# Eleven tables for all samples, 64 gathers, and a new order of work in a DLRM tower

### What does this kernel compute?

```python
# 512 samples, ids (512, 27), 27 tables of 128 columns; tables of 1000, 1250, 12500 or 125000 rows
e = jnp.stack([tbl_0[ids[:, 0]], tbl_1[ids[:, 1]], ..., tbl_26[ids[:, 26]]], axis=1)   # (512, 27, 128)
dot_products = jnp.einsum('bnd,bmd->bnm', e, e)
r, c = np.tril_indices(27, k=-1)
z = dot_products[:, c, r]                                   # 351 pairs for each sample
h = jnp.concatenate([z, dense_ctx], axis=1)                 # dense_ctx (512, 16)
h = jnp.maximum(h @ W_top1 + b_top1, 0.0)                   # (367, 512)
h = jnp.maximum(h @ W_top2 + b_top2, 0.0)                   # (512, 256)
y = h @ W_top3                                              # (256, 1)
```

### Which lines change?

Table 3 is no longer found but gathered, and table 0 is found for all samples where it was found for the last 384. Each tile then has 16 gathers (before: 17 for the first and 15 for each other), 64 in all. `ORDER` and `PACE` are new. The seven warming matmuls on the identity become five on a cleared tile, and the wait for the identity moves behind them. VectorE's first comparison is split: the first chunk alone, then the rest.

```diff
 FOUND = [(1, 0, 8), (2, 0, 8), (8, 0, 8), (12, 0, 8), (15, 0, 8), (17, 0, 8), (18, 0, 8), (22, 0, 8), (23, 0,
-         8), (25, 0, 8), (0, 128, 10), (3, 128, 10)]
+         8), (25, 0, 8), (0, 0, 10)]
...
-WARM_SECOND = 2
+WARM_SECOND = 0
...
-find 0 0, find 0 1, find 1 0, find 1 1, turn 0 0, find 2 0, find 2 1, find 3 0, find 3 1, find 4 0
-turn 0 1, find 4 1, turn 0 2, find 5 0, turn 0 3, find 5 1, turn 0 4, find 6 0, find 6 1, find 7 0
-find 7 1, turn 1 0, find 8 0, find 8 1, find 9 0, turn 1 1, find 9 1, find 10 0, turn 1 2, turn 1 3
-find 10 1, gram 0 0, gram 0 1, find 11 0, gram 0 2, gram 0 3, find 11 1, turn 2 0, turn 2 1, gram 1 0
-gram 1 1, gram 1 2, pairs 0 0, pairs 0 1, turn 2 2, pairs 0 2, gram 1 3, turn 2 3, l1 0 0, l1 0 1
-l1 0 2, l1 0 3, l1 0 4, gram 2 0, gram 2 1, gram 2 2, pairs 1 0, turn 3 0, pairs 1 1, pairs 1 2
-l2 0 0, l2 0 1, gram 2 3, l3 0, l1 1 0, turn 3 1, l1 1 1, l1 1 2, l1 1 3, l1 1 4, l2 1 0, pairs 2 0
-l2 1 1, pairs 2 1, pairs 2 2, turn 3 2, l3 1, l1 2 0, turn 3 3, l1 2 1, gram 3 0, gram 3 1, l1 2 2
-l1 2 3, l1 2 4, gram 3 2, gram 3 3, l2 2 0, l2 2 1, pairs 3 0, pairs 3 1, l3 2, pairs 3 2, l1 3 0
-l1 3 1, l1 3 2, l1 3 3, l1 3 4, l2 3 0, l2 3 1, l3 3
+find 0 0, find 0 1, find 1 0, find 1 1, turn 0 0, turn 0 1, find 2 0, find 2 1, find 3 0, find 3 1
+turn 0 2, find 4 0, turn 0 3, find 4 1, find 5 0, find 5 1, find 6 0, find 6 1, find 7 0, find 7 1
+find 8 0, turn 1 0, find 8 1, find 9 0, turn 1 1, find 9 1, turn 1 2, find 10 0, turn 1 3, turn 2 0
+find 10 1, turn 2 1, gram 0 0, gram 0 1, gram 0 2, turn 2 2, gram 0 3, gram 1 0, pairs 0 0, pairs 0 1
+pairs 0 2, gram 1 1, gram 1 2, l1 0 0, l1 0 1, l1 0 2, l1 0 3, gram 1 3, l1 0 4, l2 0 0, turn 2 3
+pairs 1 0, l2 0 1, pairs 1 1, gram 2 0, gram 2 1, l3 0, pairs 1 2, l1 1 0, gram 2 2, gram 2 3, l1 1 1
+l1 1 2, l1 1 3, l1 1 4, pairs 2 0, pairs 2 1, l2 1 0, l2 1 1, turn 3 0, pairs 2 2, turn 3 1, turn 3 2
+l3 1, l1 2 0, l1 2 1, l1 2 2, turn 3 3, l1 2 3, l1 2 4, gram 3 0, l2 2 0, l2 2 1, gram 3 1, gram 3 2
+gram 3 3, l3 2, pairs 3 0, pairs 3 1, pairs 3 2, l1 3 0, l1 3 1, l1 3 2, l1 3 3, l1 3 4, l2 3 0
+l2 3 1, l3 3
...
-8 marks_used 1, 10 marks_used 3, 12 marks_used 6, 14 marks_used 8, 16 marks_used 10, 18 marks_used 13
-20 marks_used 15, 22 marks_used 18, 24 marks_used 20, 26 turned 4, 28 marks_used 25, 30 marks_used 27
-32 marks_used 30, 34 turned 6, 36 marks_used 35, 38 marks_used 38, 40 turned 9, 42 gram_part 2
-44 gram_part 3, 46 marks_used 50, 48 gram_part 5, 50 products 2, 52 l1_done 1, 54 gram_part 7, 56 paired 6
-58 products 3, 60 l1_done 7
+8 marks_used 1, 10 marks_used 4, 12 marks_used 6, 14 marks_used 8, 16 marks_used 10, 18 marks_used 13
+20 marks_used 15, 22 marks_used 17, 24 marks_used 20, 26 marks_used 22, 28 marks_used 25, 30 marks_used 27
+32 marks_used 30, 34 marks_used 33, 36 marks_used 35, 38 marks_used 38, 40 marks_used 40, 42 marks_used 44
+44 gram_part 1, 46 gram_part 3, 48 products 1, 50 gram_part 5, 52 l1_done 2, 54 l1_done 4, 56 paired 5
+58 paired 6, 60 l1_done 5, 62 paired 8
...
+            nc.gpsimd.memset(still[:, :], 0.0).then_inc(still_ready, 1)
             nc.gpsimd.memset(ident[:, :], 0.0).then_inc(ident_zero, 1)
...
-                    nc.tensor.matmul(bank[:, 0:P], ident[:, :], ident[:, :], start=True, stop=True)
-
-            pe.wait_ge(ident_ready, 1)
+                    nc.tensor.matmul(bank[:, 0:P], still[:, :], still[:, :], start=True, stop=True)
+
+            pe.wait_ge(still_ready, 1)
             warm(WARM_FIRST, ring[:, 0, :])
...
+            pe.wait_ge(ident_ready, 1)
             pe.wait_ge(gram_cleared, 1)
...
+                        elif unit == UNITS[0]:
+                            pe.wait_ge(first_marked, 1)
...
+                            if unit == UNITS[0] and c == c0 + 1:
+                                pe.wait_ge(marked, 1)
...
+                if u == 0:
+                    nc.vector.tensor_tensor(mark_of(unit, 0), ids_ps[0:TP, 0, 0:n],
+                                            row_no[CHUNKS[j]][0:TP, 0:1].to_broadcast([TP, n]),
+                                            ALU.is_equal).then_inc(first_marked, 1)
+                    c0 = 1
```

More of the change, by code:

```diff
@@ L273, in build @@
         ident = sb("ident", [P, P])
+        still = sb("still", [P, P])
         ring = pb("ring", [P, RING_BANKS, BANK])
@@ L287, in build @@
         dense_in = sem("dense_in")
+        still_ready = sem("still_ready")
         ident_zero = sem("ident_zero")
@@ L299, in build @@
         spread = sem("spread")
+        first_marked = sem("first_marked")
         marked = sem("marked")
@@ L407, in _ @@
                         pool.wait_ge(marks_used, value)
-                    if of == "turned":
-                        pool.wait_ge(turned, value)
                     if of == "l1_done":
@@ L633, in mark @@
                     dve.wait_ge(marks_used, u - MARK_BUFS + 1)
+                if u == 0:
[3 more added lines that the diff above has]
+                    c0 = 1
                 which = row_no[CHUNKS[j]][0:TP, c0:c1].rearrange("p (c o) -> p c o", o=1)
                 index = ids_ps[0:TP, j % IDS_BANKS, 0:n].rearrange("p (o b) -> p o b", o=1)
-                nc.vector.tensor_tensor(marks_of(unit), index.to_broadcast([TP, c1 - c0, n]),
+                nc.vector.tensor_tensor(marks_of(unit)[:, c0 - c1:, :], index.to_broadcast([TP, c1 - c0, n]),
                                         which.to_broadcast([TP, c1 - c0, n]), ALU.is_equal).then_inc(marked, 1)
```

### What does the profiler show before the change?

The page is one execution under the profiler, slowest core; times in us unless marked ns, Lnnn a source line. Parts: engine busy times, 40 slices in busy tenths (PEclk is TensorE's granted clock), DMA queues, the critical chain, the costliest instruction groups (busy, mean ns, idle before and its releaser), DMA issues.

```text
span 107.9 us, 3478 instructions
## 1 busy us (share of the span) xinstructions
PE 98.5 (91%) x1500; PEld 80.0 (74%) x1500; DVE 70.0 (65%) x97; ACT 67.3 (62%) x112; POOL 68.0 (63%) x70
## 2 busy tenths in 40 slices
PE   4999889998999999999999998959959999979992
PEld 4863548776788766878788887749849898868891
DVE  5599999999999999999999905025012512007101
ACT  4296996998999999889885206224404555344341
POOL 3777877778777877887777777777777751000000
PEclk9999999999999999999999999999999999999999
DMA  2896827795979745658311212112222211000000
GB/s 46 244 267 156 238 49 220 170 279 159 250 204 268 223 105 178 203 124 252 68 46 49 68 59 55 58 49 55 64 64 55 55 33 40 6 0 6 6 0 1
DMA packets 5305, 12.06 MB, mean 112 GB/s; under 512 B 1765, under 2 KB 2277, under 8 KB 5290
## 3 DMA queue, kind: packets, MB, share of 16 engines
q1 hardware_dynamic: 3282, 7.75, 25.9%
q0 software_dynamic: 1984, 4.07, 14.8%
q10 hardware_dynamic: 24, 0.02, 0.1%
HBM read 11.83 MB, written 0.00 MB: 110 GB/s over the span
## 4 chain that ended last, share of the span: by engine, by line
PE 54%; DVE 34%; issue 7%; ACT 2%; POOL 0%; POOLq 0%; DVEq 0%; ACTq 0%
DVE marks L636 22%; PE gram_ps L530 12%; PE ring L503 11%; DVE low L619 9%; PE ring L583 5%; PE ids_ps L565 4%; PE gram_ps L503 4%; PE ring L514 3%; PE ids_ps L558 3%; PE ring L468 2%; PE ring L565 2%; PE ring L593 2%; PE ids_ps L583 2%; DVE pick L601 1%; DVE gram L657 1%
## 5 line engine op out<-in xcount | busy, mean ns | idle before, releaser
L418 POOL DMA_INDIRECT rows<-tbl,ids_sb x62 | 67.1, 1083 | 20.8 <-issue 16.2
L636 DVE TENSOR_TENSOR marks<-ids_ps,row_no 125x1024 fp32r<-125x1024 f32 (+1 forms) x39 | 44.4, 1178 | 1.2 <-PE ids_ps L462 1.2
L503 PE MATMUL ring<-marks,high 125*128 125x512 f32 (+1 forms) x64 | 25.5, 399 | 1.4 <-DVE low L619 1.4
L503 PE MATMUL ring<-marks,low 125*128 125x512 f32 (+1 forms) x64 | 24.1, 377 | 0.0
L503 PEld LDWEIGHTS ring<-marks,high 125*128 125x128 f32 x64 | 12.0, 188 | 6.8 <-DVE low L619 4.4
L619 DVE TENSOR_TENSOR low<-raw,high 125x512 fp32r<-125x512 f32 (+1 forms) x23 | 16.6, 723 | 0.0
L709 ACT ACTIVATE away<-ids_ps,row_no 125x512 f32<-125x512 f32 (+1 forms) x22 | 13.5, 670 | 4.2 <-PE ids_ps L462 4.1
L530 PE MATMUL gram_ps<-rowsT 128*27 128x27 f32 x1024 | 13.1, 193 | 2.7 <-issue 1.8
L530 PEld LDWEIGHTS gram_ps<-rowsT 128*27 128x27 f32 x1024 | 10.9, 104 | 5.4 <-issue 3.6
L503 PE MATMUL gram_ps<-marks,high 125*128 125x512 f32 x32 | 13.3, 416 | 0.4 <-DVE low L619 0.4
L695 ACT CAST high<-raw 125x1024 fp32r<-125x1024 f32 (+1 forms) x11 | 12.1, 1101 | 2.0 <-DMA raw<-tbl 2.0
(11 more groups left out here) (59 smaller groups left out, 113.3 us busy)
## 6 DMA issues: line engine op xcount, KB each, us to landing
raw<-tbl SPq DMA_DIRECT2D x9, 448.0 KB
raw<-tbl SPq DMA_DIRECT2D x2, 560.0 KB
rows<-tbl,ids_sb POOLq DMA_INDIRECT x62, 3.2
w_sb<-w SPq DMA_DIRECT2D x2, 256.0 KB
w_sb<-w SPq DMA_DIRECT2D x1, 512.0 KB, 5.1
raw<-tbl SPq DMA_DIRECT2D x9, 52.0 KB
raw<-tbl SPq DMA_DIRECT2D x2, 224.0 KB
w_sb<-w SPq DMA_DIRECT2D x1, 192.0 KB
```

Source lines behind the costliest of these rows:

```text
L418: nc.gpsimd.indirect_dma_start(out=rows[0:n, i % ROW_BUFS, s, :], out_offset=None, in_=tables[PLACES[s]], in_offset=bass.IndirectOffsetOnA ...
L503: last = nc.tensor.matmul(bank[:, 0:n], part[:, i % SPLIT_BUFS, c * D:(c + 1) * D], mark_of(unit, c), start=c == 0 and part is high, stop= ...
L636: nc.vector.tensor_tensor(marks_of(unit), index.to_broadcast([TP, c1 - c0, n]), which.to_broadcast([TP, c1 - c0, n]), ALU.is_equal).then_i ...
```

### What were the times without the change?

| | |
|---|---|
| time, median of 3 runs | 112.33 us (111.56 to 112.44) |
| time of the profiled execution | 109.73 us |
| its span | 107.9 us |
| granted TensorE clock | 1.00 |
| PE busy | 98.5 us, 91% |
| DVE busy | 70.0 us, 65% |
| ACT busy | 67.3 us, 62% |
| POOL busy | 68.0 us, 63% |

### What was predicted before the run?

It took the GpSimd gather stream to bound the last tile: +2.1 us at the last transposes and -0.7 behind them make +1.4 on 112.33, less 0.2 for the start: 113.5 us, range 111.6 to 114.8.

### What happened to the run time?

The kernel now needs 3.6% more time.

| | before | after |
|---|---|---|
| time, median of 10 runs | 111.38 us (110.18 to 112.96) | 114.8 us (113.93 to 115.78) |
| time of the profiled execution | 109.73 us | 114.49 us |
| its span | 107.9 us | 112.6 us |
| PE busy | 98.5 us | 98.2 us |
| DVE busy | 70.0 us | 65.7 us |

The ratio is 1.0355, with a 95% interval of 1.0298 to 1.0412: slower by 3.6%, nearly three times the 1.2 us that were forecast from a time before of 112.33. VectorE lost 4.3 us of work, as the diff says, and TensorE is as busy as before in a longer span.

The account below looks back on a forecast made before the run.

Parts of the forecast that it names:

- the 1.2 us that were forecast: Whole kernel: +1.4 us on 112.33 us, less 0.2 us for the start, giving 113.5 us.
- +2.1 us: Last transposes: they start near 93.6 us instead of 91.53, with TensorE waiting for the last gathered rows.
- just in time: Last transposes before the change: at 91.53 us, 2.9 us after the last issue, TensorE reaching them just then.
- It frees an engine that isn't what the last tile waits for: VectorE: free 4.6 us sooner, with little of this expected at the end.
- TensorE's queue as 2 us shorter: TensorE: it loses about 2 us of products.
- Its strongest rival: Last transposes: TensorE's queue, not the gathers, sets their time, giving about 110.5 us; faster by over 1% had chance 0.17.
- The last issue was put 2.1 us later: GpSimd's last issue, at 88.60 us: 2.5 us later for two gathers, less 0.4 for a wait that mostly goes.
- The tail: Behind the last transposes: the new order starts the last tile's first layer sooner after its regrouping, -0.7 us.
- put at 2.3: Last tile: the bare chain of regrouping, copy, transpose and copy takes about 2.3 us, against 3.0 before.
- The start: Start of the kernel: gains perhaps 0.3 us, entered in the sum as 0.2 us less.

Follow-up runs that it names:

- the kernel with the filled waits: The changed kernel with three warming matmuls ahead of each of five transposes of turns 2 1 and 2 2, where TensorE stood for rows: 117.68 us, ratio 1.061.

### Why was the prediction wrong?

**What set the end.** The prediction let the last gathers set it: the 64th gather's rows land near 93.6 us, TensorE waits for them, +2.1 us. That step failed. The last transposes came at 96.10 us and waited for nothing. With GpSimd's late waits taken out the last gather was issued 1.7 us sooner, at 91.05 us, and the kernel took 114.47 us against 114.8: no change. TensorE's own queue set the time of the last tile. Most likely it did so in the kernel before as well: its last transposes ran without any wait for rows, and with the new start alone, which leaves the first gather where it was, it took 109.84 us against 110.98. That no such wait stood in the trace could have been seen beforehand. The prediction took "just in time" for "bound by". That it had a loss at all, and so the right sign, was luck: its +2.1 us stood for a wait that didn't happen.

**The main cause.** In the new order TensorE stands idle for data ahead of the last transposes. It is busy for as long as before (98.2 us, was 98.5) and idle for 14.4 us, where it was idle for 9.4. It stands 4.8 us for gathered rows that are still on their way, in the transposes of tile 2 (`turn 2 0` to `turn 2 2`); the kernel before had no such wait. And it stands 1.5 us for the regrouping of tile 0. TensorE is through its finds 5.6 us sooner (60.57 us, was 66.17), but the gathers of these rows are not sooner: the 39th is issued at 59.85 us, was 59.03. So the transposes, which the new order also sets close behind the finds or ahead of their last half, come before their rows. Tile 0's products now need the last found table and stand behind the last find; before, its last regrouping was covered by the second half of that find, and now nothing stands behind the products to cover it.

**How far this is shown.** The waits are read from the trace of the changed kernel. What each of them costs at the end isn't settled. With three turns moved back these waits for rows were gone and the last transposes came 2.6 us sooner in the profiled run, although 2.95 us of holes with no releaser had come in; the time was 113.46 us, with runs from 111.61 to 114.73, ratio 1.03 against 1.0355, and the intervals overlap. With tile 0 also freed of the last find and 62 gathers the kernel took 109.14 us; the kernel with the three turns moved back and 62 gathers took 112.87, and by the ratios of the two (0.9877 and 1.0155) that is about 3 us. But that step also took 1.2 us of find products off TensorE, moved more turns, and had only 0.26 us of the holes, so it shows that another order and table split is faster, and not how much of it is tile 0's place. Nor did tile 0's products lose much idle time to fill when they were moved: in the kernel before TensorE was busy for 12.44 of the 13 us from 57 us on and was through its finds 3.9 us behind VectorE.

**The sum, redone.** From TensorE's last find product to the last transposes: 25.4 us before (66.17 to 91.53), 35.5 after (60.57 to 96.10), so 10.2 more; the finds ended 5.6 sooner; net +4.6. The terms, from the timeline: tile 0's products, which stood ahead of that point before, 3.7; two parts of a first layer that now stand ahead of the last transposes, 0.9; waits for rows, 4.2 (the other 0.6 lies ahead of this stretch); the wait for tile 0's regrouping, 1.5. That is 10.3. Against it, four transposes moved out of the stretch, 0.4, and the two holes of the kernel before, 2.3, are gone. So some 2.5 us more are needed than these terms give. They are spread over the transposes, the pairs' products and the first layers, each of which took longer for the same number of products, in part at the lower clock; no run here separates them.

**The freed engine.** "It frees an engine that isn't what the last tile waits for" holds: VectorE was done with its part of the finds at 57.5 us instead of 62.3, and nothing came of it. But the prediction counted TensorE's queue as 2 us shorter and never asked where its work stands and what data it meets there. Its strongest rival, that TensorE's queue sets the time, had the right engine and gave 110.5 us; the sign was the opposite.

**The gathers' own time.** The last issue was put 2.1 us later and came 4.2 later. 2.5 are the two gathers; 0.8 came beside the finds, as the 39th shows; the rest are waits for TensorE's late stages, among them 1.47 us for the first layer of tile 0. These late waits are an effect of the loss, not its cause. What two gathers cost in a kernel that isn't otherwise late stays open: leaving them out took 0.6 us off with intervals that overlap. It need not be nothing. In the kernel that took 109.14 us TensorE waited 0.87 and 0.16 us for rows just ahead of the last transposes, so there the stream is near to being the bound, and an estimate from the 0.94 + 0.30 us of one gather is that each further one ahead of these rows puts them off by up to 1.25 us.

**The tail.** 0.7 us were to come back behind the last transposes. 16.4 us became 16.5. The first layer did start sooner behind the start of the regrouping (105.13 behind 102.64, 2.5 us; it was 3.0 and was put at 2.3). But the second layer of tile 2 now stands ahead of most of the last tile's products, and the regrouping started 6.5 us behind the last transposes (102.64 behind 96.10) where it was 6.0.

**The start.** Put at 0.2 us to 0.3; alone it gives 0.9 (ratio 0.9915, 0.9872 to 0.9958). If the parts add, the rest of the change costs about 4.4% (1.0355 / 0.9915), more than the whole shows.

**The clock.** It fell to 0.50 from about 69 to 76 us, behind the stretch in which TensorE was busy for 8.10 of 13 us; that is the lower of the two levels, 1.2 GHz. The Trainium skill, "TensorE: Matmul & The Clock Gate", section "HAM oscillation — how this bites in real kernels", tells how waits for data drop the clock, so that the work behind them starts slow; the trace agrees. In the profiled execution the loss by it was small: two first-layer products took 0.75 us at 75.56 against 0.49 at 94.22, and 128 small products 1.85 us at 73.72 against 1.80 at 82.38; with the few others in that stretch an estimate is under 1 us. Where the dip lies over more large products it costs more: with the new start alone, 16 second-layer products took 2.54 us at 81.62, in a dip, and 1.95 us in the kernel before, at 81.09. Of the kernel before on the chip of that run, seven runs with a granted clock of 1.00 took 110.4 us in the mean, four with 0.984 or 0.985 111.9 and two with 0.969 113.1; the changed kernel had 0.97 or 0.955 in every run. A run with more standing may have both the lower clock and the longer time, so these means aren't the price of the clock, but they leave its share of the loss open above the 1 us of the trace. It isn't all there is: the kernel with the filled waits took 116.56 us in its one run at 1.00.

### What carries over to other kernels?

A change that takes work off one engine brings the engine behind it sooner to everything that a third one delivers, and the third is no faster. Ask of each piece in the queue whose data it needs, when they come, and what stands there to cover the wait. Ask of a rebalancing first which consumer now needs the last result of the bound stage. Before calling a stream the bound, look whether its consumer waits for it at all; no wait means that the consumer is at least as late, and only delaying or hastening the stream tells which of the two it is.

### What did the runs show of the hardware?

An indirect gather's issue on GpSimd is longer when it starts inside a VectorE subtraction of two SBUF operands, and not beside a comparison that reads PSUM. The timeline of the kernel before:

```profile
23.00 1.22 DVE L636 TENSOR_TENSOR marks<-ids_ps,row_no 125x1024 fp32r<-125x1024 f32 x1
23.08 0.95 POOL L418 DMA_INDIRECT rows<-tbl,ids_sb  x1 [0.30 <-issue]
24.14 0.69 DVE L619 TENSOR_TENSOR low<-raw,high 125x512 fp32r<-125x512 f32 x1
24.34 1.31 POOL L418 DMA_INDIRECT rows<-tbl,ids_sb  x1 [0.30 <-issue]
...
25.87 0.69 DVE L619 TENSOR_TENSOR low<-raw,high 125x512 fp32r<-125x512 f32 x1
25.95 1.43 POOL L418 DMA_INDIRECT rows<-tbl,ids_sb  x1 [0.30 <-issue]
```

The extra time is the rest of the subtraction less 0.12 us: 0.49 us left and 0.37 more, 0.61 left and 0.49 more. In the changed kernel a subtraction at 52.51 of 0.97 us and a gather at 52.60 give 0.88 left and 0.76 more (1.70 us). A gather that started 0.10 us ahead of a subtraction (56.53 and 56.63) took 0.94. The Trainium skill, "SBUF — State Buffer", section "Who interferes with whom", has a port pair that VectorE and GpSimd lock against each other, and says that a `tensor_tensor` with both inputs in SBUF contends with GpSimd's reads; the trace agrees. It also tells of a probe in which `tensor_tensor` didn't stall a DMA; the issues of the indirect DMAs here were stalled. Beside the finds this makes the pace three gathers in 4.6 us, where 0.94 + 0.30 us each would be 3.7.

TensorE stood 1.2 to 1.6 us inside or right behind long runs of 27-column products with no wait that the profile shows (at 64.14 and 69.49 with the turns moved back, at 70.27 and 78.67 in the kernel before). Ahead of the last transposes these holes sum to 2.3 us in the kernel before, to nothing in the changed one, to 2.95 with the turns moved back and to 0.26 in the kernel of 109.14 us, so they are as large as the differences between these kernels. What TensorE does there no run here tells.
